# Attention scores from fp32 keys and queries in four row quadrants, with transposed gate and up products, in a fused transformer layer on eight cores

**Profile.** The page is one execution under the profiler, slowest core; times in us unless marked ns, Lnnn a source line. Parts: engine busy times, 40 slices in busy tenths (PEclk is TensorE's granted clock), DMA queues, the critical chain, the costliest instruction groups (busy, mean ns, idle before and its releaser), DMA issues.

```text
span 193.4 us, 2591 instructions; the slowest of 8 cores (185.5 to 193.4 us)
## 1 busy us (share of the span) xinstructions
PE 132.9 (69%) x1006; PEld 71.8 (37%) x1006; DVE 141.1 (73%) x178; ACT 115.6 (60%) x135; POOL 31.2 (16%) x49
## 2 busy tenths in 40 slices
PE   0196997000093989998999956489999995675640
PEld 0132997000031336565666532133444482122210
DVE  2446679920065687899999997697677699999953
ACT  2827659999100022434999996996787759872000
POOL 2003113270200000121122332033121200221000
PEclk9999888655555555688888886757888888558999
DMA  7899999999936900532605656046164302333001
GB/s 200 253 309 317 289 284 333 364 318 193 348 118 148 190 15 5 183 146 111 218 7 217 219 192 236 9 151 210 73 217 152 140 36 108 112 108 108 0 0 54
DMA packets 10491, 32.36 MB, mean 167 GB/s; under 512 B 1520, under 2 KB 2480, under 8 KB 10256
## 3 DMA queue, kind: packets, MB, share of 16 engines
q0 software_dynamic: 6048, 22.02, 34.3%
q1 hardware_dynamic: 4432, 10.19, 18.6%
HBM read 30.15 MB, written 1.44 MB: 163 GB/s over the span
## 4 chain that ended last, share of the span: by engine, by line
PE 35%; DVE 30%; DMA 15%; SPq 11%; issue 5%; ACT 1%; DVEq 0%
PE ps L785 16%; DMA q_scr<-q_parts 9%; DVE w_all L486 6%; DVE ring L478 6%; SPq L233 5%; PE ps L624 5%; DVE row_max L559 4%; DVE w_all L491 4%; DMA xT_sb<-xT 4%; SPq L230 3%; DVE ring L471 2%; PE ps L664 2%; PE ps L718 2%; DVE ring L474 2%; PE ps L700 2%
## 5 line engine op out<-in xcount | busy, mean ns | idle before, releaser
L331 ACT ACTIVATE ring<-ring 128x1024 f32<-128x1024 f32 x42 | 44.1, 1049 | 13.0 <-DVE ring L471 12.9
L331 ACT ACTIVATE w_all<-w_all 128x1024 f32<-128x1024 int32 (+1 forms) x42 | 43.9, 1046 | 0.0
L417 ACT ACTIVATE probs<-ps 128x1024 f32<-128x1024 f32 (+1 forms) x24 | 19.1, 808 | 34.9 <-PE ps L700 34.5
L559 DVE TENSOR_REDUCE row_max<-ps 128x1 f32<-128x1024 f32 (+2 forms) x24 | 22.4, 947 | 19.8 <-PE ps L670 19.8
L301 POOL DMA_DIRECT2D scales_sb<-scales x21 | 16.7, 805 | 100.0 <-DVE w_all L491 99.6
L785 PE MATMUL ps<-w_all,x1T 128*128 128x512 f32 (+1 forms) x64 | 32.0, 668 | 0.7 <-ACT x1T L440 0.7
L664 PE MATMUL ps<-k_stack,q_stack 111*128 111x512 bf16 (+1 forms) x32 | 13.5, 472 | 23.9 <-DMA q_stack<-q_parts 20.6
L478 DVE TENSOR_TENSOR ring<-ring 128x1024 f32<-128x1024 f32 x21 | 25.6, 1217 | 4.8 <-ACT ring L331 4.8
L486 DVE TENSOR_TENSOR w_all<-ring,w_all 128x1024 f32<-128x1024 f32 x21 | 25.7, 1224 | 2.2 <-ACT w_all L331 0.5
L491 DVE SCALAR_TENSOR_TENSOR w_all<-w_all,scales_sb 128x1024 f32<-128x1024 f32 x21 | 25.6, 1220 | 0.4
L809 PE MATMUL ps<-w_all,hidT 128*128 128x512 f32 x28 | 17.1, 744 | 10.6 <-DVE w_all L491 10.6
(11 more groups left out here) (63 smaller groups left out, 117.1 us busy)
## 6 DMA issues: line engine op xcount, KB each, us to landing
scales_sb<-scales POOLq DMA_DIRECT2D x21, 512.0 KB, 4.5
w_all<-codes POOLq DMA_DIRECT2D x18, 512.0 KB, 6.5
xT_sb<-xT SPq DMA_DIRECT2D x4, 512.0 KB, 9.5
w_all<-codes SPq DMA_DIRECT2D x3, 512.0 KB, 9.9
wq_sb<-wq SPq DMA_DIRECT2D x1, 1024.0 KB, 14.7
wo_sb<-wo POOLq DMA_DIRECT2D x1, 1024.0 KB, 13.2
k_scr<-k_parts SPq DMA_DIRECT2D x3, 256.0 KB
wkv_sb<-wkv SPq DMA_DIRECT2D x1, 512.0 KB, 5.5
```

Source lines behind the costliest of these rows:

```text
L331: act.activation(of, source, ACT.Prelu, bias=b, scale=a, alpha=alpha).then_inc(term_d, 1)
L417: act.activation(probs[:, g % 2, ROUND_AT[i]:ROUND_AT[i] + ROUND_N[i]], ps[:, bank:bank + 2, :].rearrange("p a n -> p (a n)")[:, 0:ROUND_N ...
L559: dve.reduce_max(row_max[:, g, blk:blk + 1], both[:, 0:256 * (blk + 1)], AX.X).then_inc(max_d, 1)
```

**Starting point.**

| | us |
|---|---|
| median time | 191.3 |
| the profiled execution: its own time is the span on its slowest core | 193.4 |
| TensorE busy (weight loads 71.8 beside it) | 132.9 |
| VectorE busy | 141.1 |
| of that the five conversion steps (L478 25.6, L486 25.7, L491 25.6, L471 14.5, L474 14.4) | 105.8 |
| ScalarE busy | 115.6 |
| GpSimd busy | 31.2 |
| chain that ended last: TensorE 35%, VectorE 30%, DMA 15%, SyncE's queue 11% | |

**Reference program.**

```python
# x: (1, 1024, 512)
q = (x @ Wq) as (32 heads, 1024, 16); k, v = (x @ Wkv) as (8 groups, 1024, 16), each serves 4 heads
scores = where(key > query, -inf, q @ k.T)
weights = softmax(scores / 4)
x = layernorm(x + (weights @ v) @ Wo + bo)
W = NF4_CODE[codes].reshape(-1, 64) * absmax[:, None]       # gate, up: (1792, 512); down: (512, 1792)
x = layernorm(x + (silu(x @ Wg.T) * (x @ Wu.T)) @ Wd.T)
```

**Change tried.** Keys and queries stay fp32 and in SBUF. Group g = 2j + h lies in the 32 partitions of quadrant j, 16 of them for h = 0 and 16 for h = 1. Keys are copied twice (kT), with the other group's lanes kept apart from one lane that is set to one; queries are copied twice (q_zero), with the other group's lanes zero, and the row maximum of each query, transposed, is subtracted from them whole (`shift`), so that it meets the lane of ones. A product contracts 32 rows, and the products of different quadrants stand beside each other in the program. Masks are bf16 products added into the same bank. Maxima and scores alternate in an order that is written out (PE_ORDER). A context product takes all 4 heads' columns at once (512 or fewer) instead of one head's. Gate and up are computed with the weights stationary, so that the hidden values come out transposed. The ring of conversion buffers shrinks from 5 pairs to 4, and the plans are new.

```diff
-            for part, done in enumerate((part_h, part_m, part_l)):
-                sp.wait_ge(done, 2)
-                for g in range(SEC_G):
-                    k_direct(g, part + 1)
-                k_store(part)
...
-            for s, groups in READS:
-                for parts in (3, 2, 1):
-                    read_q(s, groups, parts)
-                    read_k(s, groups, parts)
...
-        NPAIR, NSCALE = 5, 3
+        NPAIR, NSCALE = 4, 3
...
+                act.activation(kT[:, h, 0:512], ps[:, BK_K[0], :], ACT.Identity, bias=lanes[:, 4 + h:5 + h],
+                               scale=lanes[:, 2 + h:3 + h]).then_inc(k_lo, 1)
...
+        MAXIMA = (((3, 0, 512, 0),), ((3, 512, 512, 0),), ((2, 0, 512, 0),), ((1, 0, 512, 0),), ((0, 0, 256, 0), (2, 512, 256, 256)))
+        SCORES = (((0, 0),), ((1, 0), (7, 448)), ((2, 0), (6, 384)), ((3, 0), (5, 320)), ((4, 0),))
...
+            def shift(sec):
+
+                dve.wait_ge(max_T, sec + 1)
+                dve.tensor_tensor(q_zero[:, sec, :], q_zero[:, sec, :], ps[:, BK_T, :], ALU.subtract).then_inc(shift_d, 1)
...
+            def products(kind, k, step):
+
+                h, u = round_of(k)
+                bank = banks(kind, k)
+                for a, j in enumerate(quads_of(kind, k)):
+                    rows = slice(ROW * j, ROW * j + ROW)
+                    if kind == "m":
+                        blk, k0, n, col = MAXIMA[u][step]
+                        mm = pe.matmul(ps[:, bank + a, col:col + n], q_zero[rows, h, blk * P:(blk + 1) * P], kT[rows, h, k0:k0 + n],
+                                       start=True, stop=k0 + n < 2 * P * (blk + 1))
+                    else:
+                        kt, col = SCORES[u][step]
+                        n = n_of(kt)
+                        mm = pe.matmul(ps[:, bank + a, col:col + n], kT[rows, h, kt * P:(kt + 1) * P], q_zero[rows, h, QC - n:QC],
+                                       start=True, stop=False)
+                return mm
...
+                    else:
+                        kt, col = SCORES[u][step]
+                        mm = pe.matmul(ps[:, bank + a, col:col + REP * SUB], mask_k[rows, 0:P], mask_q[rows, 0:REP * SUB],
+                                       start=False, stop=True)
...
-                    for r in range(REP):
-                        mm = pe.matmul(ps[32 * r:32 * r + 32, bank, col + TOK - n // REP:col + TOK], v_ones[:, kt, g, :],
-                                       pr[:, :, r, :], start=kt == 0, stop=kt == 4)
+                    for j in range(QUADS):
+                        mm = pe.matmul(ps[ROW * j:ROW * (j + 1), BK_CTX, QC - n:QC], v_ones[:, kt, 2 * j + h, :],
+                                       probs[:, (2 * k + 1 - j // 2) % NPROB, j % 2, col:col + n], start=kt == 0, stop=kt == 4)
...
-                    mm = pe.matmul(ps[:, 2 * (s % 2) + which, 0:w], x1T[:, c, :], w_all[:, n, c0:c0 + w],
-                                   start=c == 0, stop=c == KC - 1)
...
+                for j in range(w // P):
+                    for c in range(KC):
+                        n, c0 = (4 * s + 2 * which + c // 2, c % 2 * SLAB) if w == SLAB else (4 * s + which, c * w)
+                        weights_done(pe, n)
+                        mm = pe.matmul(ps[:, 2 * (s % 2) + which, j * TOK:(j + 1) * TOK], w_all[:, n, c0 + j * P:c0 + (j + 1) * P],
+                                       x1T[:, c, :], start=c == 0, stop=c == KC - 1)
...
-            def transpose_hidden(s):
...
+DVE_PLAN = ("cccaac", "ccacacacac", "", "", "c", "c", "", "", "c", "a", "", "", "c", "", "a", "", "ca", "ca", "a",
+            "ac", "ca", "sa", "ca", "cc", "sssacscacsa", "acsscascas", "caa", "asccacaaacccsasa", "assacac",
+            "acacscas", "accsaacsa", "asas")
...
+PE_ORDER = (
+    pair_of("m", 0) + pair_of("m", 1) + one("v4") + pair_of("m", 2) + one("v5") + pair_of("m", 3) + one("v6")
+    + pair_of("m", 4) + one("v7") + pair_of("m", 5) + one("t0") + mixed(12, 0) + mixed(13, 1) + mixed(14, 2) + mixed(15, 3)
+    + one("c0") + mixed(16, 4) + mixed(17, 5) + one("c1") + mixed(18, 6) + mixed(19, 7) + one("c2", "t1") + pair_of("s", 4) + one("c3")
+    + pair_of("s", 5) + one("c4") + pair_of("s", 6) + one("c5", "n0") + pair_of("s", 7) + one("c6", "n1") + pair_of("s", 8)
+    + one("c7") + pair_of("s", 9) + one("c8", "n2", "c9"))
```

More of the change, by code:

```diff
@@ L23 @@
 QC = REP * TOK
-HALF_G = G // 2
-NSEC = 4
-SEC_G = G // NSEC
+QUADS = G // 2
+NSEC = 2
 M = 1792
@@ L101, in build_program @@
[L101 to L104, removed]
+        scales = at("scales_sb", 116, [P, NSCALE, B], F32)
+        NPROB = 6
+        probs = at("probs", 128, [P, NPROB, 2, 512], F32)
+        hid = at("hid", 128, [P, 2, SLAB], F32)
+        hidT = at("hidT", 132, [P, MJ, TOK], F32)
+        v_ones = at("v_ones", 152, [P, KT, G, ROW], F32)
@@ new lines, in build_program @@
+        kT = at("kT", 160, [P, 2, T], F32)
+        q_zero = at("q_zero", 168, [P, 2, QC], F32)
+        x1T = at("x1T", 172, [P, KC, TOK], F32)
+        row_max = at("row_max", 174, [P, NSEC, NBLK, QUADS, ROW], F32)
+        piece_max = at("piece_max", 178, [P, NSEC, 6, QUADS], F32)
+        ident_f = at("ident_f", 178.5, [P, P], F32)
+        lanes = at("lanes", 179, [P, 6], F32)
+        mask_q = at("mask_q", 179.25, [P, P], BF16)
+        mask_k = at("mask_k", 179.5, [P, 2 * P], BF16)
+        xTo = at("xTo_sb", 180, [P, KC, TOK], F32)
@@ new lines, in build_program @@
+        warm = at("warm", 182, [P, 512], BF16)
+        wo = at("wo_sb", 183, [P, KC, D], F32)
+        x1 = at("x1", 191, [P, D], F32)
+        bo = at("bo_sb", 193, [P, D], F32)
+        ctx_raw = at("ctx_raw", 195, [P, REP, TOK], F32)
+        ctx_T = at("ctx_T", 197, [P, KC, TOK], F32)
+        ctx_tok = at("ctx_tok", 199, [P, D // 2], F32)
+        sum_inv = at("sum_inv", 200, [P, REP * QUADS], F32)
+        eps = at("eps", 200.125, [P, 1], F32)
+        ln_stats = at("ln_stats", 200.1875, [P, 6], F32)
@@ L157, in weights_done @@
             engine.wait_ge(scaled_d, n + 1)
[L159 to L190, removed]
@@ L193, in build_program, with banks @@
[L193 to L197, removed]
+        UNITS = 5
+        NUNIT = NSEC * UNITS
+        NROUND = 2 * NUNIT
+        AT = {r: n for n, r in enumerate(r for turn in PE_ORDER if turn[0][0] in "ms" for r in turn)}
+        rounds = list(AT)
+        def banks(kind, k):
+            return 2 * (AT[kind, k] % 3)
@@ L199, in n_of, with slot_free_again @@
+        def slot_free_again(engine, kind, k):
+            turn = AT[kind, k] - 3
+            if turn >= 0:
+                was, before = rounds[turn]
+                engine.wait_ge(max_d if was == "m" else exp_d, before + 1)
+        MAXIMA = (((3, 0, 512, 0),), ((3, 512, 512, 0),), ((2, 0, 512, 0),), ((1, 0, 512, 0),), ((0, 0, 256, 0), (2, 512, 256, 256)))
+        SCORES = (((0, 0),), ((1, 0), (7, 448)), ((2, 0), (6, 384)), ((3, 0), (5, 320)), ((4, 0),))
         def n_of(kt):
             return QC - REP * SUB * kt
-        READS = ((1, slice(SEC_G, 2 * SEC_G)), (2, slice(2 * SEC_G, G)))
@@ L218, in _ @@
             load_codes(2)
[L219 to L222, removed]
+            sp.dma_start(mask_q[:].bitcast(U16), t["masks"][:, 0:P]).then_inc(masks_in, 16)
+            sp.dma_start(mask_k[:].bitcast(U16), t["masks"][:, P:3 * P]).then_inc(masks_in, 16)
@@ L223, in _ @@
             sp.dma_start(ident_f[:], t["ident"]).then_inc(ident_in, 16)
[L225 to L235, removed]
@@ L550, in reduce @@
-            def reduce(k):
-                g, i = divmod(k, 3)
-                dve.wait_ge(max_s, k + 1)
-                b = slots("m", k)
-                both = ps[:, b:b + 2, :].rearrange("p a n -> p (a n)")
-                if i == 2:
-                    dve.reduce_max(row_max[:, g, 0:1], both[:, 512:768], AX.X)
-                blk = NBLK - 1 - i
-                dve.reduce_max(row_max[:, g, blk:blk + 1], both[:, 0:256 * (blk + 1)], AX.X).then_inc(max_d, 1)
-            for k in range(NMAX):
-                if k in MAX_BEFORE_T:
-                    steps()
-                    negative(MAX_BEFORE_T.index(k))
-                steps()
-                reduce(k)
@@ L567, in _ @@
-            steps()
-            negative(NSEC - 1)
+            dve.memset(warm[:], 1.0).then_inc(warm_d, 1)
+            dve.memset(row_max[:], 0.0).then_inc(rm_set, 1)
+            steps()
+            dve.wait_ge(lanes_in, 16)
+            dve.wait_ge(k_proj, 1)
+            for h in range(2):
+                dve.tensor_scalar(kT[:, h, 512:1024], ps[:, BK_K[1], :], lanes[:, 2 + h:3 + h], lanes[:, 4 + h:5 + h],
+                                  ALU.mult, ALU.add).then_inc(k_hi, 1)
+            steps()
@@ new lines, in _, with maxima @@
+            dve.wait_ge(q_proj, 1)
+            dve.wait_ge(q_even, 1)
+            dve.tensor_scalar(q_zero[:, 1, :].rearrange("p (b r i) -> p b r i", r=REP, i=SUB),
+                              ps[:, BK_Q, :].rearrange("p (r b i) -> p b r i", r=REP, i=SUB),
```

(160 more changed lines are left out.)

321 lines of the change are left out of this document (79 added, 242 removed).

**Effect.** Faster: a run takes 12.5% less time than it did.

| | before | after |
|---|---|---|
| median time, us | 192.56 (191.17 to 196.06, four executions) | 168.76 (166.69 to 168.99, four) |
| ratio, with its 95% interval | | 0.8746 (0.863 to 0.8862) |
| the profiled execution: span on its slowest core, us | 193.4 | 164.8 (its own time 166.69) |
| VectorE busy and idle in the span, us | 141.1 and 52.3 | 134.3 and 30.5 |
| mean granted clock of TensorE on that core | 0.746 | 0.885 |

The kernel is 12.5% faster. Of the kernel with the old gate and up only one execution of four, 176.06 us, is undisturbed, the other three took 180.04 to 180.42 us, and so its time stands without an interval.

A forecast was written before the change was run, and what follows sets the result against it. Key and query transfers through DRAM were taken to bound the kernel where the change acts, VectorE and TensorE sharing the limit later. First norm at 104 us plus 61 us behind it gave 165 us, range 156 to 179.

The forecast's parts named there:

- Start of the attention: Key and query projections, half the values and copies: first maxima start near 28 us instead of 63.
- The sum: Whole kernel: first layer norm starts at 104 us, 61 us follow behind it, giving 165 us.
- Row quadrants beside each other: Score products: if four row quadrants overlap, four heads in fp32 cost about four bf16 products, 0.56 us each.
- The rival: Attention: quadrants run serially or the clock stays low, first norm near 135 us, kernel about 196 us; no separate chance given.
- First norm at 104 us: Start of the first layer norm: 28 us plus conversion steps 45, maxima 22.4, small work 4 and gaps 5.
- 5 us of gaps: VectorE between the first maxima and the first layer norm: allowance of 5 us for gaps.
- 22.4 us: VectorE's maxima ahead of the first norm: still read 20480 columns, so they keep about 22.4 us.
- The conversion steps: VectorE ahead of the first norm: 45 steps, 45 us, from 1.01 us each in the table.
- 61 us behind the norm: From the first norm to the end: TensorE and VectorE work, transposes ahead, lost overlap and last norm, 61 us.
- gate and up 30.5 us: TensorE behind the norm: 224 instructions of 128 columns, about 30.5 us against 32.0 before; hidden transposes go.
- down 17.1: TensorE behind the first norm: the down product needs 17.1 us.
- the lump of 13 us: Behind the first norm: allowance within the 61 us for transposes ahead, lost overlap and the last norm.

**Why the prediction was right.**

The forecast was 165 us, range 156 to 179, on the ground that a late start of the attention is taken away. The kernel takes 168.76 us.

**Main cause.** The kernel before built its bf16 stacks by DMA, partly through DRAM, and VectorE, which follows a fixed order of steps, waited 19.8 us for score products. With those transfers alone left out (the scores are then wrong, the work of the engines is the same), the old kernel takes 175.25 us instead of 193.84 (ratio 0.9068, the whole change 0.8746): three quarters of the gain. The output projection then starts at 104.0 us, where it started at 118.4 before and starts at 106.1 in the changed kernel; the other 5 us show behind the norm, where TensorE's granted clock was 0.88 instead of 0.79 on the cores compared, and no run isolates the clock. VectorE is idle for 52.3 us with the transfers and for 33.7 without them, at the same 141 us of work, and the wait for score products is down to about 1 us. The reverse agrees: a trip of keys and queries through DRAM, put into the changed kernel, delays its first products by 15.9 us and its time by 17.1 us.

**The rest.** Between the old kernel without the transfers (span 174.3 us) and the changed one (164.8 us) VectorE is busy 6.3 us less and idle 3.2 us less. By its groups, splitting and negating (8.3 us) are gone, the maxima fell from 26.0 to 24.0 us, and copies, shifts and clearing of the new form took 5.1. This split is read from the traces; no run isolates it. It does not come from cheaper score products: TensorE was busy with them for 43.2 us in the old kernel without the transfers and for 50.9 us, masks included, in the changed one.

**Start of the attention: right, but not against 63 us.** First products were forecast near 28 us and came at 29.31. VectorE took up the maxima only at 31.75: it had waited 11.4 us for its codes in the first 31 us, and conversion steps stood ahead of the maxima in its order. The forecast set its 28 us against 63 us, and took VectorE's 19.8 us for a wait for the first products. The first products of the kernel before ran at 53.3 us; 63.1 us is when the products on the stacks read back from DRAM began, and the 19.8 us are five waits, the longest 14.4. The sum does not use the 63.

**Row quadrants beside each other: right.** Four groups' products of 512 columns in fp32, eight instructions, take 2.09 us at the low clock, 0.52 us for a group; the forecast had 0.56 us for a bf16 product of 512 columns, and two of them in a row took 0.85 us at the low clock. So the new product is somewhat dearer, not equal, and the limit stayed with VectorE, busy for 68.9 of the 78 us from 31 to 109 us. Forced into one quadrant, eight instructions take 7.19 us and the kernel 283.77 us. The rival, by which quadrants run one after another and the kernel takes 196 us, was thus a real one with far too small a price: with one quadrant the granted clock was 0.50 from 42 to 215 us. The Trainium skill, TensorE: Matmul & The Clock Gate, section on packing small matmuls by row and column tiling, gives 3.07 times for four row tiles of 512 columns. This case has 7.19 against 2.09 us, 3.4 times for fp32 at the low clock, and that figure holds here.

**First norm at 104 us: 5.5 us too early.** It began at 109.49, and at 121.95 in the kernel before (the 118.35 us that the forecast set beside its 104 is the projection ahead of the norm). The start was 3.7 us later for VectorE, and I allowed 5 us of gaps where it idled 9.1 us between 31 and 109 us. Its work there was 68.9 us, where I had 71. Inside that work the maxima were put too low: 22.4 us is the row of 24 of the 32 reductions and covers 18,432 of the 20,480 columns; the other eight took 3.3 us more, and in the changed kernel all maxima took 24.0 us. The conversion steps were put too high to match, as 1.01 us is the mean length of one, and neighbouring ones overlap (two of 0.69 us start 0.61 us apart).

**61 us behind the norm: 5.7 us too long.** Measured 55.3. VectorE's share was nearly right: 44 steps and 3 us more make 47.4, and it was busy for 49.3 us. TensorE's products had been sized at the old kernel's clock: gate and up 30.5 us forecast and 26.8 measured, down 17.1 and 13.1, at a granted clock of 0.96 where it had been 0.79. The mis-sized term of the sum is the lump of 13 us on top of either engine's 47, for transposes ahead, lost overlap and the last norm: VectorE, which was the limit, idled only 6.0 us. Whether the higher clock shortened that idle time is not shown.

**Luck.** The 5.5 us too few and the 5.7 us too many cancelled, and so the sum came closer than its terms. The mechanism is no luck: with the transfers alone left out, the old kernel's norm begins at 107.9 us.

**The new gate and up save next to nothing by themselves, as the sum had it.** In the old kernel alone they give a ratio of 0.9956 (0.9915 to 0.9997), since 24 conversion steps followed the last slab. In the changed kernel, whose plan puts the last hidden values late, putting the old form back costs 7 us (176.06 us in a single execution), as all 28 down instructions then wait for the last transpose. With that transpose moved behind the down products that don't need it, and its copy behind ScalarE's last terms, the time is 170.85 us. What counts is that nothing of TensorE's stands between the hidden values and the down products that are ready to run.

**Span and time.** I set the profile's span equal to the metric. The profiled execution has a span of 164.8 us and a time of 166.69 us, the median being 168.76; so the forecast of 165 is 3.8 us low.

**What to carry to other kernels.**

Where an engine works through a fixed order of steps, look for the wait that no step of it can fill. In these runs time lost there went into the end: 15.9 us of delay in the changed kernel gave 17.1 us, and 18.6 us less idle time in the old one gave 18.6 us, though the engine was only 73% busy. A test that takes out the transfer alone sizes it before any rewriting. If small transfers only serve to rearrange operands so that one cheap product can be used, a dearer product on operands where they lie can be the better choice, as long as several of them share the array and TensorE is not the limit. Before crediting a change of form, look at what the old form forced into order, and try to move only that.

**What the runs showed of the hardware.**

Serial score products cost twice what they would at the full clock. The products are 38,912 columns in two instructions each; at the 0.43 us for 512 columns that the first loads show, one after another they would take 65 us, 23 us more than the 41.6 us that TensorE is busy with them in the changed kernel. They took 140.8 us and the kernel 115 us more. The granted clock was 0.50 from 42 to 215 us, while TensorE was busy 94 to 96% of the time, and at the 0.85 us per load seen there the same columns make 129 us. The step is seen within the first sixteen instructions: a load followed the one before by 0.43 us, then by 0.85.

The wait for codes grew. VectorE's first clip step waits for them 7.6 us in all in the kernel before and 13.8 us in the changed one, 11.4 of it in the first 31 us. The DMA share of those 31 us was 0.94 before and 0.81 in the changed kernel, so these figures do not show fuller queues as the reason, and the cause stays open.
